# Four row buffers in place of two, and six unused products ahead of each pair's transposes

**Profile.** One profiled execution on the slowest core, in us unless ns is written; L12 is line 12 of the kernel. 1 busy time (PEld: TensorE's weight loads), 2 busy tenths in 40 slices (PEclk: granted clock), 3 DMA queues, 4 the chain that ended last, 5 costly groups with the idle time before them and its releaser, 6 DMA issues.

```text
span 527.1 us, 13646 instructions
## 1 busy us (share of the span) xinstructions
PE 451.1 (86%) x4154; PEld 407.2 (77%) x4155; DVE 262.5 (50%) x697; ACT 193.7 (37%) x489; POOL 231.7 (44%) x526
## 2 busy tenths in 40 slices
PE   5899999999976979897978967018999999999993
PEld 3699999999975757665655755018999999999993
DVE  5785756657534856666766663871212222221221
ACT  2224344343327655565555542002222222222220
POOL 3033343433333554655556553364345454454312
PEclk9799999999997655657566575556999999999997
DMA  8855656656322121212212220213556655655530
GB/s 235 260 209 181 209 194 195 205 205 209 115 96 70 51 62 51 69 54 63 63 55 66 54 72 22 70 38 90 140 147 169 177 140 154 174 161 154 160 114 5
DMA packets 34504, 65.35 MB, mean 124 GB/s; under 512 B 5046, under 2 KB 22902, under 8 KB 34474
## 3 DMA queue, kind: packets, MB, share of 16 engines
q1 hardware_dynamic: 31256, 58.99, 37.6%
q0 software_dynamic: 3072, 5.76, 3.9%
q10 hardware_dynamic: 146, 0.22, 0.2%
HBM read 52.66 MB, written 13.03 MB: 125 GB/s over the span
## 4 chain that ended last, share of the span: by engine, by line
PE 59%; DMA 12%; SPq 10%; issue 7%; DVE 5%; POOL 4%; ACT 1%; DVEq 0%; POOLq 0%
PE s_ps L735 17%; PE p_ps L746 11%; DMA token_rows<-row 10%; PE p_ps L597 7%; PE o_ps L554 7%; PE s_ps L554 5%; SPq L472 3%; SPq L475 3%; PE p_ps L603 3%; SPq L483 2%; DVE row L1085 2%; DMA w_sb<-wtok 2%; POOL tile_v L402 2%; PE j_ps L722 1%; PE j_ps L677 1%
## 5 line engine op out<-in xcount | busy, mean ns | idle before, releaser
L735 PE MATMUL s_ps<-gT,x_mem 97*128 97x128 f32 (+1 forms) x768 | 93.7, 279 | 0.9 <-ACT gT L878 0.9
L735 PEld LDWEIGHTS s_ps<-gT,x_mem 97*128 97x128 f32 (+1 forms) x768 | 92.3, 195 | 1.6 <-ACT gT L878 1.6
L872 ACT ACTIVATE qk_all<-s_ps 128x384 f32<-128x384 f32 x64 | 31.4, 491 | 114.8 <-PE s_ps L735 114.8
L1294 DVE TENSOR_TENSOR qk_all<-p_ps,b_sb 128x192 f32<-128x192 f32 x32 | 11.4, 357 | 115.1 <-PE p_ps L746 115.1
L746 PE MATMUL p_ps<-w_sb,qk_all 128*128 x384 | 67.5, 326 | 0.0
L650 PE MATMUL p_ps<-cst,pr 128*128 128x128 f32 x192 | 43.8, 391 | 25.8 <-POOL pr L911 25.4
L650 PEld LDWEIGHTS p_ps<-cst,pr 128*128 128x128 f32 x192 | 32.8, 201 | 38.9 <-issue 30.7
L746 PEld LDWEIGHTS p_ps<-w_sb,qk_all 128*128 128x128 f32 x384 | 61.6, 190 | 0.0
L677 PE MATMUL j_ps<-wproj_sb,oT 96*128 96x200 f32 (+1 forms) x128 | 46.9, 511 | 2.5 <-ACT oT L837 1.8
L1036 DVE TENSOR_REDUCE sqr<-sq 121x128 f32<-121x1024 f32 x25 | 48.0, 1919 | 1.2 <-ACT sq L780 1.2
L983 POOL DMA_INDIRECT out<-qk_all,s_at x32 | 32.3, 1011 | 29.4 <-POOL s_at L980 29.4
(11 more groups left out here) (159 smaller groups left out, 762.8 us busy)
## 6 DMA issues: line engine op xcount, KB each, us to landing
x_mem<-w SPq DMA_DIRECT2D x32, 576.0 KB
x_mem<-xcol SPq DMA_DIRECT2D x25, 512.0 KB, 3.3
token_embed<-emb SPq DMA_DIRECT2D x24, 292.0 KB, 2.2
vb<-token_embed SPq DMA_DIRECT2D x64, 73.5 KB
w_sb<-w SPq DMA_DIRECT2D x24, 192.0 KB, 2.6
w_sb<-wtok SPq DMA_DIRECT2D x8, 336.0 KB, 6.1
token_rows<-row SPq DMA_DIRECT2D x64, 39.0 KB
hin<-token_embed SPq DMA_DIRECT2D x64, 38.3 KB
```

Of the source, the lines that this page charges most:

```text
L735: mm = pe.matmul(h_ps[t.par][hb][:, i * TILE:(i + 1) * TILE], w1s[t.par][0:kr, k, f * 128:(f + 1) * 128], gT[0:kr, k, :], start=(k == 0), ...
L872: act.activation(hT[t.par][:, hb * FH:(hb + 1) * FH, :].rearrange("p f t -> p (f t)"), h_ps[t.par][hb][:, 0:FH * TILE], ACT.Gelu).then_inc ...
```

**Old kernel.**

| | us or share |
|---|---|
| time, median of 3 runs | 530.4 (529.96 to 531.41) |
| time of the profiled execution | 529.0 |
| its span in the trace | 527.1 |
| TensorE matmul busy | 451.1 (86%) |
| VectorE, ScalarE, GpSimd busy | 262.5, 193.7, 231.7 |
| granted TensorE clock, mean | 0.829 of full |

**Computes.**

```python
h = tok(x)                       # shifted patches, layer norm, product to width 192
h = h + attn(layernorm(h))       # q, k, v; softmax(q k^T / 4) v per image and head; projection
h = h + ffn(layernorm(h))        # router argmax over 8 experts; gelu(x W1 + b1) W2 + b2, times the probability

def attn(hidden_states):
    q, k, v = split(hidden_states @ w_attn + b_attn)
    w = softmax(einsum('bhsd,bhtd->bhst', q, k) / sqrt(16))
    a = einsum('bhst,bhtd->bhsd', w, v)
    return a @ w_proj + b_proj
```

**Patch.** The row buffers and their semaphores become four, and a pair uses buffer p.ring (its number modulo 4) in place of p.par (modulo 2). The sum of a pair waits for the store of the pair four before it, where it waited for the pair two before it. A new function issues six products of the 128x128 unit matrix with itself on TensorE, between the projection and the transposes; they write columns 384 to 511 of the two PSUM banks whose columns 0 to 383 the transposes write. Nothing reads them, and they wait for nothing of the pair at hand.

```diff
-        row = [sb(f"row{i}", [128, ROW]) for i in range(2)]
+        row = [sb(f"row{i}", [128, ROW]) for i in range(4)]
...
-        row_out = [sem(f"row_out{i}") for i in range(2)]
+        row_out = [sem(f"row_out{i}") for i in range(4)]
...
-                                 row[p.par][a * SLOT:a * SLOT + SEQ, :]).then_inc(row_out[p.par], 16)
+                                 row[p.ring][a * SLOT:a * SLOT + SEQ, :]).then_inc(row_out[p.ring], 16)
...
+            def keep_busy(p):
+                if isinstance(p.n, int) and p.n == 0:
+                    pe.wait_ge(qk_sb, BLOCKS)
+                    pe.wait_ge(v_sb, BLOCKS)
+                at_least(pe, pt_sb, 2 * p.n)
+                for i in range(6):
+                    pe.matmul(pt_ps[i % 2][:, 384:512], ident, ident, start=True, stop=True)
+
...
                 if p := pair(-1):
+                    keep_busy(p)
                     turn_probs(p)
...
-                at_least(dve, row_out[p.par], p.half * 32)
+                at_least(dve, row_out[p.ring], p.quad * 32)
                 at_least(dve, lg_done, p.n - 1)
-                dve.tensor_tensor(row[p.par][:, 0:EXT], pj_ps, hin[p.ring][:], ALU.add).then_inc(h1_done, 1)
-                statistics(p, row[p.par][:, 0:DIM], bn2, row[p.par][:, MEAN:VAR + 1], h1_done, bn2_done, mv2_done)
+                dve.tensor_tensor(row[p.ring][:, 0:EXT], pj_ps, hin[p.ring][:], ALU.add).then_inc(h1_done, 1)
+                statistics(p, row[p.ring][:, 0:DIM], bn2, row[p.ring][:, MEAN:VAR + 1], h1_done, bn2_done, mv2_done)
```

More of the change, by code:

```diff
@@ L506, in _ @@
             tiles_loop(sp, tile_body)
+            for i in range(4):
+                sp.wait_ge(row_out[i], 32 * (PAIRS // 4))
             for i in range(2):
-                sp.wait_ge(row_out[i], 32 * (PAIRS // 2))
                 sp.wait_ge(res_out[i], 16 * (TILES // 2))
@@ L938, in scale_logits @@
                 pool.wait_ge(rs2_done, p.n + 1)
-                pool.tensor_tensor(lscaled[:], row[p.par][:, DIM:EXT], row[p.par][:, RSTD:RSTD + 1].to_broadcast([128, EXPERTS]),
+                pool.tensor_tensor(lscaled[:], row[p.ring][:, DIM:EXT], row[p.ring][:, RSTD:RSTD + 1].to_broadcast([128, EXPERTS]),
                                    ALU.mult).then_inc(lscaled_done, 1)
@@ L950, in body @@
                 if p := pair(-3):
-                    inverse_deviation(row[p.par][:, VAR:VAR + 1], ve2[:], row[p.par][:, RSTD:RSTD + 1], p.n,
+                    inverse_deviation(row[p.ring][:, VAR:VAR + 1], ve2[:], row[p.ring][:, RSTD:RSTD + 1], p.n,
                                       mv2_done, ve2_done, rs2_done)
@@ L961, in _ @@
             pool.wait_ge(idx_done, 1)
-            for i in range(2):
-                pool.wait_ge(row_out[i], 32 * (PAIRS // 2))
+            for i in range(4):
+                pool.wait_ge(row_out[i], 32 * (PAIRS // 4))
             def gather(t):
```

**After the run.** Run time went down by 6.7%.

The kernel after takes 495.9 us (median of 4 runs, 491.3 to 499.2) against 530.2 us (528.0 to 531.4): a ratio of 0.933 with a 95% interval of 0.925 to 0.940. The forecast was 513 us, with 500 as the lower end of its range; the gain is 34 us where 17 were expected.

What follows compares the result with a forecast made beforehand. With four buffers the store ring stops binding, and a round, TensorE's 4.1 us plus 0.3 of waits, takes 4.4 us against 5.0. Over 28 rounds that saves about 17 us, giving 513 us, range 500 to 531.

Steps and rivals of the forecast that it cites:

- the path through VectorE and GpSimd: Attention stage, scores to scores two rounds on, via maxima, row sum, statistics, division, turn and mix; binds once four buffers are in.
- TensorE's sum: Attention stage, per round: turn 0.8, mix 0.5, scores 0.6, projection 0.7, products 1.5: 4.1 us, plus 0.3 of waits, 4.4.
- The ring binds, whatever TensorE does: Attention stage before the change: sum 0.4, loads and stores about 2.8, landing 1.9 make 5.1 us; four buffers stop it binding.
- The buffers alone are worth 0.6 us a round: Attention stage: the sum could start 1.24 us earlier on a path spanning two rounds, so about 0.6 us a round.
- The products hold the clock near full: Attention stage: the six products were expected to raise the clock from mostly 0.50 to 0.67 to near full for most rounds.
- The products lie on the path: Attention stage: six products are added TensorE work, 1.5 us a round near full clock, an estimated 2.7 at half.
- 28 rounds: Attention stage: the number of rounds over which 4.4 us against 5.0 was to save about 17 us.
- The way to be slower, a clock that stays at half with 7.4 us a round: Attention stage bound by TensorE: 2.4 us more in 28 rounds, some 67 us, about 597 us; chance of slower 0.18.

**Why the prediction was right in direction and wrong in size.**

The main cause of the gain is that a ring through memory no longer sets the round. In the kernel before, the sum of a pair onto its row waited for the store of the pair two before, and that store stood on its queue behind four loads which waited for the preceding sum: 5.01 us a round. With four buffers and none of the unused products the kernel took 491.1 us, against 530; with the products and two buffers 527.1 us. So the buffers account for the whole gain. Part of it came by way of a higher clock that followed them: with four buffers and no products, a round where the clock was at half took 4.55 us, and one at full clock 3.69. The full clock with the ring left in place, which the products gave with two buffers, saved 0.1 us a round.

The step that failed is the size of the round after the change: the forecast had 4.4 us, measured were 3.87. It came out at 4.4 twice over, from the path through VectorE and GpSimd and from TensorE's sum, and both were too long. Of the 17 us by which the forecast was short, the half microsecond a round makes some 15 over its 28 rounds; the rest is the number of rounds, in part taken back by a first sum that came later.

- **The ring binds, whatever TensorE does: right.** With the products added to the kernel with two buffers the granted clock was 1.00 from the first row to the last, and the round was still 4.92 us. With two buffers and the store issued ahead of the loads, the kernel took 492.4 us. Two buffers were too few only because of where the store stood on the queue. In the chain of the kernel before the landing of the store took 1.7 to 2.1 us in 21 of the 26 rounds that waited for it, and 2.3 to 3.7 in the others. The Trainium skill, "DMA: Bandwidth & Descriptors", section "Anatomy of one DMA — SWDGE (gpsimd) path", gives about 2 us as the fixed time of a transfer issued by GpSimd and puts most of it down to the receipt of the last write; the trace agrees on the size, in most rounds, for this store of SyncE's queue, and no run here shows what the time consists of.

- **The buffers alone are worth 0.6 us a round: this step failed.** They are worth 1.16 (5.01 to 3.85). I had taken only VectorE's wait of 1.24 us for the store off a path over two rounds. From scores to scores that path was 10.06 us before (251.09 to 261.15), so this left 8.8 us, with TensorE's pieces at half clock, though the same forecast expected the clock near full. With four buffers and no products the path at full clock was 7.37 us: the turn (the transposes of the probabilities) took 0.87 in place of 1.54, and mix and scores became shorter too.

- **The products hold the clock near full: right, but the gain did not need them.** With them the clock was 1.00 from the first row to the last, against 0.61 before. Without them, with four buffers, it still rose to a mean of 0.91, and was 1.00 from 220 to 280 us; with two buffers and the store ahead of the loads it was 0.96. Shorter rounds and a higher clock came together. I had not asked what the clock would do with the buffers alone.

- **The products lie on the path: right, and mis-sized.** After the change the round is TensorE's sum: projection 0.89, products 1.34, turn 0.65, mix 0.51, scores 0.49, together 3.88. I had 0.7, 1.5, 0.8, 0.5 and 0.6, 4.1, and then added 0.3 of waits that are not there: 4.4. The products' 1.5 came from a group of another stage. With nine products in place of six the round grew by the 0.67 us of the three more to 4.56, and the kernel took 514.1 us; with three it took 486.6 us, where the path through VectorE and GpSimd binds and a round is 3.65 us.

- **28 rounds: too few.** From the first sum to the last there are 31. The forecast was 28 times 0.6, 17 us; measured were 31 times 1.14, 35.5 us, less 2.0 us by which the first sum came later.

- **The way to be slower, a clock that stays at half with 7.4 us a round, did not occur:** with three, six or nine products the clock was 1.00 from the first row to the last.

The six products are thus no part of the gain as a whole: they even out the clock and then cost about what that saves. The totals with none (491.1 us, ratio 0.919 to 0.934) and with six (495.9 us, 0.925 to 0.940) are not told apart; three (486.6 us, 0.907 to 0.924) beat six.

What remains open is what exactly lets the clock stay high in the kernel with four buffers alone. TensorE does the same work there in 119.5 us in place of 155.4; whether that is the reason was not tried. In the kernel before it also rose now and then, and fell again.

**What to carry to other kernels.**

Where a wait for a store ends last in each round, follow it back through the issuing queue: what stands ahead of the store, and what that waits for. A store behind loads that wait for the newest result makes a ring, and either more buffers or a changed order on the queue cuts it; here both gave the same 0.93. Size the path that binds next at the clock that will then be granted, and work that only keeps an engine busy is to be tried with less of it, and with none.

**What was not expected of the hardware.**

The granted clock does not follow the busy share of the page. Two windows of 5 us of the kernel before, then one of the kernel with four buffers and no products (length, busy us of TensorE, its weight loads, VectorE, ScalarE, GpSimd, then the clock, DMA share and GB/s):

```profile
235.00:240.00 5.00, 4.89 (x59) 3.64 (x58) 3.30 (x9) 3.00 (x9) 2.90 (x7) 0.50 0.22 62
240.00:245.00 5.00, 3.72 (x83) 2.96 (x82) 3.21 (x10) 3.13 (x9) 2.94 (x7) 0.86 0.23 62
```

```profile
250.00:255.00 5.00, 3.56 (x97) 2.71 (x99) 4.28 (x12) 3.91 (x13) 3.84 (x10) 1.00 0.29 75
```

TensorE was busy 4.89 us of 5 at 0.50 and 3.56 of 5 at 1.00: the same instructions take longer at the lower clock (the six transposes of a pair 1.54 us from 238.56 in the first window, 0.87 from 253.16 in the last), so a high share there shows slow work, not much work. And the kernel before ran rounds of the same length at either level: 5.07 us from sum to sum from 234.6 to 239.7, mostly at 0.50, 5.23 from 265.1 to 270.3, where the window was granted 0.87. That alone, in the trace of the kernel before, could have told that the clock would give next to nothing until the ring was cut.

```profile
265.00:270.00 5.00, 2.87 (x57) 2.37 (x58) 3.23 (x9) 2.65 (x9) 2.90 (x7) 0.87 0.23 62
```

One smaller thing: in the changed kernel every fourth round is 4.22 us, not 3.88, with TensorE idle ahead of the scores for a time that no wait explains (the chain has 0.27 us without a wait at 228.27, after the mix). The loop's body holds four rounds, so the extra time may belong to the jump back to its start; that was not tried.
